# Written-out attention with a ring of five gathered pieces, and wide seam transfers in an image convolution

## The chip, the cores and the metric

The kernel runs on one core of one Trainium2 chip. The metric is the device time of one execution in microseconds. Three runs of the kernel before took 10638.6, 10671.41 and 10678.61 us; the median is 10671.41 us. Everything is in fp32.

The engines are named as the profile names them: PE is TensorE (PEld its weight load), DVE is VectorE, ACT is ScalarE, POOL is GpSimd, SP is the queue that issues most DMA transfers.

## The reference, cut to what matters

The input `x` has the shape (4, 96, 256, 256): batch B, channels C, rows H, columns W. Two layers are applied, each as `x = x + layer(groupnorm(x))`.

Layer 0 is an attention over windows of 8 x 8 pixels. There are 4096 windows with 64 positions each. Every window is given three neighbour windows by a similarity of pooled values:

```
w = softmax(sim_score, axis=-1)                     # (4096, 3)
neighbors = xw[sim_index]                           # gather of whole windows
context = einsum('nk,nkpc->npc', w, neighbors)      # weighted sum of three windows
q = xw @ Wq + bq;  k = context @ Wk + bk;  v = context @ Wv + bv
attn = softmax(einsum('npc,nqc->npq', q, k) * scale)
out = (einsum('npq,nqc->npc', attn, v) + lepe) @ Wp + bp   # lepe: depthwise 3x3 in the window
```

Layer 1 projects to two branches (`xc`, `z`), puts a depthwise 3x3 convolution over the whole image and a SiLU on `xc`, runs a scan over the 65536 pixels in both directions, normalises over the channels, gates with `silu(z)` and projects back.

## The kernel before, in words

The kernel is a row of stages. Each has its own buffers and semaphores and ends with a barrier over all engines: setup of weights, image statistics, choice of the neighbours (`top_windows`), window convolution (`window_convs`), attention (`attend`), projection (`project_in`), image convolution (`image_convs`), two scans (`scan_pass`) and the output (`norm_gate_out`). Within a stage, each engine has its own program in a fixed order; semaphores are the only coupling. The order is written by hand.

**Attention.** A unit is 16 windows, so there are N = 256 units. A turn is 8 units (128 windows), T = 32 turns. While the units of turn i are computed, the weighted sum of neighbour windows (`d_mix`, 128 windows on the partitions) is made for a turn to come. It is made in quarters h = 0 to 3 of the 6144 values of a window. Each quarter needs three gathered pieces j = 0, 1, 2 of 128 x 1536 values (768 KB). GpSimd issues the gathers (L990, `gather`) into the ring `near_in`; ScalarE multiplies piece 0 with its weight (L846, `weigh`); VectorE adds pieces 1 and 2 (L927, `add_near`). The ring has `RING = 4` slots, so a piece may be issued once the piece four before it is used. Mixing is done in the steps k = 6, 7 (h = 0, 1) and k = 0, 1 of the next turn (h = 2, 3), as `mixed` says. In the steps k = 2 to 5, TensorE transposes the finished sum (L752, `cross`) and ScalarE copies it to `d_cx` (L852).

The rows that a gather fetches are listed in `every`, which VectorE fills once (L909) for all turns. GpSimd copies three columns of it into one of two lists `idx` ahead of piece 0 of each quarter (L978, `list_rows`). This copy waits until both additions of the quarter two before are done.

In each step, TensorE makes queries (L741), values (L761), scores (L774), turns the probabilities (L784) and applies them (L795). VectorE takes the maximum (L942), subtracts it (L944), adds the attention result to the partial sum (L955), takes statistics (L960), sums (L966) and inverts (L968). GpSimd multiplies the exponentials with the inverse (L1016), once a unit. L795 of unit n-1 waits for L955 of unit n-2. VectorE's order in a mixing step is: L927 (j = 1), L942, L944, L955, L960, L927 (j = 2), L966, L968.

`units` drives the steps. The first two turns and the last two are written out; the 28 turns between are a loop of 14 passes with two turns each, where waits and addresses are computed from a register.

**Image convolution.** Channels are handled one at a time. SP loads a channel of `xc` (two transfers of 512 KB, L1221) to 128 partitions and stores the result to `u` (four transfers of 256 KB, L1226). The vertical taps are a banded matrix product within blocks of 64 rows. The rows at the seams of these blocks (3 cuts per image) come out of a second product, `seam(i)`, once per group of 6 channels (16 groups), TensorE L1323 and ScalarE L1367. Its input `seam_x` has 96 partitions. Before, the partitions are ordered (image, row, channel), and POOL loads them at the start of the stage in 48 transfers (4 images x 4 rows x 3 cuts), each over 6 partitions with 16 groups x 1 KB in every partition (L1267). The results `seam_u` are stored by SP in 24 transfers (L1257), each from 6 partitions, after all other stores of the stage have landed.

**Projection and output.** Both read small weights (`w["inw"]`, `w["centre"]`, `w["mean"]`, `w["wo"]`, `w["onwb"]`, `w["scale"]`) that the setup stage loads (L116) and that stay in SBUF throughout.

Of the kernel before, what the change touches and what calls it, by code (L numbers as in the profile page):

```python
# [29 lines left out]
def unit_constants():  # L30
# [4 lines left out]
    for t in range(9):  # L35
# [3 lines left out]
        for w in range(2):  # L39
# [3 lines left out]
    seams = np.stack([np.kron(np.eye(B), np.kron(np.eye(4, k=1 - dy)[:, 1:3], np.eye(SEAM))) for dy in range(3)],  # L43
                     axis=1).astype(np.float32)
# [43 lines left out]
def setup_weights(core, w):  # L88

    nc, d = core.nc, core.d  # L90
    with core.stage() as k:
# [16 lines left out]
            (w["group"][:], d["group"]), (w["centre"][:], d["centre"]), (w["mean"][:], d["mean"]),  # L108
            (w["inw"][:], d["in_w_t"]), (w["wo"][:], d["wo_t"]),
            (w["onwb"][:], d["onwb"]), (w["scale"][:], d["scale_w"]),  # L110
# [444 lines left out]
def attend(core, w, stats, nbr_w, nbr_i, gscale, gbias):  # L555
# [20 lines left out]
    RING = 4  # L576
# [8 lines left out]
    with core.stage() as k:  # L585
# [13 lines left out]
        every = k.sb("d_every", [128, T, QUARTERS, TOPK], U32)  # L599
        idx = k.sb("d_idx", [128, 2, TOPK], U32)  # L600
# [19 lines left out]
        every_set, idx_set, weighed, summed, crossed, kept = (  # L620
            k.sem("d_" + n) for n in ("every_set", "idx_set", "weighed", "summed", "crossed", "kept"))
        got = [k.sem(f"d_got{s}") for s in range(RING)]

        def wait(eng, sem, value):
            if not isinstance(value, int) or value > 0:
# [30 lines left out]
        def within(t):  # L656
            return not isinstance(t, int) or 1 <= t < T

        def turned_before(k, i):

            count = (i + 1) * TURNS + 4 * min(max(k - FIRST, 0), 4)
            return min(count, T * TURNS) if isinstance(count, int) else count

        def piece(h, j):
            return (h * TOPK + j) % RING

        def piece_landed(t, h, j):
            return t * (QUARTERS * TOPK // RING * 16) + ((h * TOPK + j) // RING * 16 + 16)

# [16 lines left out]
        with nc.Block() as block:  # L686
# [41 lines left out]
            def _(pe):  # L728
# [17 lines left out]
                def cross(t, e):  # L746

                    if e == 0:
                        pe.wait_ge(summed, t * (2 * QUARTERS) + (2 * QUARTERS + 4))
# [77 lines left out]
                units(step)(pe)  # L827

            @block.scalar
            def _(act):  # L830
                nc.scalar.preload_act_table(ACT.Exp)

                def set_current(t, side):

                    nc.scalar.copy(gbcur[:, side:side + 1], biases[:, bass.ds(t, 1)] if not isinstance(t, int) else
                                   biases[:, t:t + 1])
                    nc.scalar.activation(gcur[:, side, :], w["g"][:], ACT.Copy,
                                         scale=scales[:, bass.ds(t, 1)] if not isinstance(t, int) else
                                         scales[:, t:t + 1]).then_inc(cur_set, 1)

                def weigh(t, h):

                    wait(act, crossed, t * TURNS)
                    act.wait_ge(got[piece(h, 0)], piece_landed(t, h, 0))
                    core.apart(act)
                    nc.scalar.activation(quarter(h), near_in[:, piece(h, 0), :], ACT.Copy, scale=nbr_w[:, t, 0:1]  # L846
# [18 lines left out]
                def step(n, k, i, side, live):  # L865
# [33 lines left out]
                    if k == 1 and (not isinstance(n, int) or 0 <= n < N - BODY):  # L899
                        set_current(i + 1, 1 - side)  # L900

                units(step)(act)

            @block.vector
            def _(dve):
                nc.vector.memset(at[:], 0.0)
                nc.vector.memset(cx[C:C + 1, :, :, :], 1.0).then_inc(ones, 1)
                for h in range(QUARTERS):
# [1038 lines left out]
```

## Time and profile before

| | us |
|---|---|
| median of three runs | 10671.41 |
| the profiled execution | 10668.65 |
| its span (first to last instruction) | 10666.9 |
| attention units, first to last | 2639 to 5083 |
| projection | up to 6050 |
| image convolution | 6050.9 to 6855.4 |

Busy in the whole span: PE 85%, DVE 63%, ACT 56%, POOL 31%; the mean granted TensorE clock is 0.927 of full. A span counts from the first to the last instruction. Times of rows are microseconds from the start of the span unless marked ns. "DMA share" is the time that the packets took over the time of 16 DMA engines; it says how occupied the engines are, not how much they move, which is the GB/s beside it. Where a row says "<-", the engine sat idle until the thing behind the arrow was done; "issue" means that the profile shows nothing it waited for.

### The profile page before, as it was taken

Reading aid. Unit: us, or ns where it says so; the run is one execution under the profiler, and the core shown is the slowest. Engines: PE = TensorE matmul, PEld = TensorE weight load, DVE = VectorE, ACT = ScalarE, POOL = GpSimd, SP = SyncE. Lnnn points to the kernel's source line nnn. Section 1 sums busy time; section 2 is a strip of 40 time slices with the busy share of each in tenths; the row PEclk is TensorE's granted clock in tenths of the full one; section 3 lists DMA queues with packets and bytes.
Section 4 is the critical chain, followed back from the end, with each engine's and each line's share of the span. In section 5 each row is a group of like instructions: output and inputs, shape, how many; then the busy total and the mean of one; then the engine's idle time right before and its main releaser. Section 6 shows DMA issues by size and latency. Waiting matters only on the chain. (4 is left out here: it accounts for less than half of the span.)

```text
span 10666.9 us, 141682 instructions
## 1 busy us (share of the span) xinstructions
PE 9018.5 (85%) x45522; PEld 4870.8 (46%) x45522; DVE 6713.5 (63%) x7204; ACT 5960.9 (56%) x7223; POOL 3294.2 (31%) x2004
## 2 busy tenths in 40 slices
PE   0477878885888898888899788699998999899999
PEld 0335656564777777777333233233332333333333
DVE  8993433434666666666433233399998999755555
ACT  7734454543555555555233234488886777555555
POOL 0000000001332333332000100177776777544444
PEclk9987878787989999999999899899999999999999
DMA  9606675756777777877799999655546777799999
GB/s 225 157 12 177 165 188 155 193 153 197 234 249 238 248 247 240 252 237 215 255 334 332 251 288 311 213 177 177 177 166 247 263 262 263 230 292 275 279 276 273
DMA packets 994767, 2432.02 MB, mean 228 GB/s; under 512 B 461181, under 2 KB 660893, under 8 KB 834717
## 3 DMA queue, kind: packets, MB, share of 16 engines
q1 hardware_dynamic: 525734, 1919.47, 58.8%
q0 software_dynamic: 73472, 407.44, 11.8%
q10 hardware_dynamic: 395264, 100.67, 4.5%
q8 instruction: 245, 4.01, 0.2%
q14 instruction: 52, 0.43, 0.0%
HBM read 1518.97 MB, written 908.33 MB: 228 GB/s over the span
## 5 line engine op out<-in xcount | busy, mean ns | idle before, releaser
L1618 POOL TENSOR_TENSOR s_db<-s_dl,s_ui 128x1024 f32<-128x1024 f32 x384 | 910.0, 2370 | 827.0 <-DVE s_dl L1656 827.0
L1612 POOL TENSOR_TENSOR s_acc<-s_yt,s_acc 128x1024 f32<-128x1024 f32 x384 | 909.0, 2367 | 501.3 <-DVE s_yt L1651 256.7
L1645 DVE TENSOR_TENSOR_SCAN s_hs<-s_da,s_hs,s_p_b 128x1024 f32<-128x1024 f32 x384 | 900.7, 2346 | 40.2 <-ACT s_da L1561 0.5
L1826 POOL TENSOR_TENSOR o_gt<-o_tn,o_zi 96x1024 f32<-96x1024 f32 x256 | 602.9, 2355 | 840.7 <-DVE o_tn L1809 840.7
L1506 PE MATMUL s_p_c<-s_xd,s_pick 128*128 128x512 f32 x1536 | 753.2, 613 | 16.2
L1506 PE MATMUL s_p_d<-s_xd,s_wdt 128*128 128x512 f32 x1536 | 736.5, 602 | 7.5 <-DVE s_dl L1656 5.8
L795 PE MATMUL d_p_o<-d_at,d_vt 128*96 128x128 f32 x4096 | 575.3, 301 | 192.2 <-DVE d_pr L955 178.6
L1156 DVE TENSOR_SCALAR p_xo<-p_px,p_bcur 96x1024 f32<-96x1024 f32 x256 | 327.6, 1280 | 580.4 <-PE p_pz L1126 545.2
L1807 DVE TENSOR_TENSOR o_tn<-o_p_y,o_rs 96x1024 f32<-96x1024 f32 x256 | 312.4, 1220 | 583.5 <-ACT o_rs L1783 583.5
L1342 PE MATMUL v_pc<-v_xi,v_band 64*64 64x512 f32 x4608 | 520.7, 601 | 169.3 <-issue 113.4
L795 PEld LDWEIGHTS d_p_o<-d_at,d_vt 128*96 128x96 f32 x4096 | 533.0, 184 | 220.9 <-issue 200.7
L1171 ACT ACTIVATE p_zo<-p_pz,p_bcur 96x1024 f32<-96x1024 f32 x256 | 283.4, 1110 | 626.2 <-DMA mid_zs<-p_zo 416.9
L927 DVE SCALAR_TENSOR_TENSOR d_mix<-d_near,nbr_w,d_mix 128x1536 f32<-128x1536 f32 x256 | 489.8, 1913 | 226.5 <-DMA d_near<-mid_xg,d_idx 187.0
L527 PE MATMUL l_pt<-w_ident,l_xn 96*128 96x96 f32 x2048 | 385.0, 364 | 291.8 <-ACT l_xt L416 237.4
L761 PEld LDWEIGHTS d_p_v<-w_wvp,d_cx 96*128 96x128 f32 x4096 | 540.1, 199 | 176.9 <-issue 137.2
L501 POOL DMA_DIRECT2D mid_part<-l_xr x128 | 65.1, 508 | 1726.1 <-DVE l_xr L490 1573.3
L1016 POOL TENSOR_TENSOR d_ex<-d_ex,d_rs 128x512 f32<-128x512 f32 x256 | 288.5, 1127 | 994.3 <-DVE d_rs L968 992.7
L761 PE MATMUL d_p_v<-w_wvp,d_cx 96*128 96x96 f32 x4096 | 563.6, 282 | 29.3 <-ACT d_vt L877 29.3
L490 DVE TENSOR_TENSOR l_xr<-l_pw,l_xr 96x512 f32<-96x512 f32 x512 | 351.5, 687 | 364.2 <-PE l_pw L512 364.2
L741 PE MATMUL d_p_t<-d_xw,d_gcur 96*97 96x512 f32 x1024 | 522.6, 635 | 57.5 <-issue 53.6
L872 ACT ACTIVATE d_tq<-d_p_t,d_gbcur 97x1024 f32<-97x1024 f32 x256 | 285.3, 1114 | 483.6 <-PE d_p_t L741 481.2
L990 POOL DMA_INDIRECT d_near<-mid_xg,d_idx x384 | 473.7, 1233 | 264.8 <-POOL d_idx L978 99.1
(182 smaller groups left out, 19671.3 us busy)
## 6 DMA issues: line engine op xcount, KB each, us to landing
s_ui<-mid_u SPq DMA_DIRECT2D x384, 512.0 KB, 4.4
a_x<-in_x SPq DMA_DIRECT2D x128, 768.0 KB, 9.6
l_xr<-in_x SPq DMA_DIRECT2D x128, 768.0 KB, 7.5
mid_xg<-l_xn ACTq DMA_DIRECT2D x128, 768.0 KB, 7.2
mid_part<-l_xr POOLq DMA_DIRECT2D x128, 768.0 KB, 6.9
d_pr<-mid_part SPq DMA_DIRECT2D x128, 768.0 KB, 5.4
d_xw<-in_x SPq DMA_DIRECT2D x128, 768.0 KB, 5.6
mid_x<-d_pr SPq DMA_DIRECT2D x128, 768.0 KB, 4.6
```

The costliest lines, as they stand in the source:

```text
L527: mm = nc.tensor.transpose(pt[g % 2][:, i * C:(i + 1) * C], xn[:, g // GPR % NS, 2 * pair:2 * pair + 2, :].rearrange("c n s -> c (n s)"), ...
L741: mm = nc.tensor.matmul(p_t[:, h * 512:(h + 1) * 512], gcur[:, (side + k // BODY) % 2, :], row[:, lo:lo + 8], start=True, stop=True)
L761: mm = nc.tensor.matmul(p_v[:, j * C:(j + 1) * C], windows(k, lo, lo + 2, side)[0:C].rearrange("c n s -> c (n s)"), w["wvp"][:], start=Tru ...
L795: mm = nc.tensor.matmul(p_o[:, 2 * j:2 * j + 2, :, :].rearrange("c n r k -> c (n r k)"), vt[:, k % 2, j, :], at[:, k % 2, 2 * j:2 * j + 2, ...
L927: nc.vector.scalar_tensor_tensor(quarter(h), near_in[:, piece(h, j), :], nbr_w[:, t, j:j + 1], quarter(h), ALU.mult, ALU.add).then_inc(sum ...
L990: pool.indirect_dma_start(near_in[:, piece(h, j), :], None, near[:], bass.IndirectOffsetOnAxis(idx[:, h % 2, j:j + 1], 0)).then_inc(got[pi ...
L1342: mm = nc.tensor.matmul(pc[j % 2 * GROUPS + 2 * t + r][64 * h:64 * h + 64], band[lines, j % 2, dx, :], xi[lines, j % SLOTS, t, 2 * h:2 * h ...
L1506: mm = nc.tensor.matmul(to[:, h * MM:(h + 1) * MM], lhs[rows, h, :], xd[rows, s % 2, :], start=True, stop=True)
L1612: nc.gpsimd.tensor_tensor(to, yt[:, g, :], to, ALU.add).then_inc(added, 1)
L1618: nc.gpsimd.tensor_tensor(db[:, m, :], dl[:, m, :], ui[:, ss, gg, :], ALU.mult).then_inc(gained, 1)
L1645: nc.vector.tensor_tensor_scan(hs[:, m % 4, r], da[:, m % 2, r], p_b[:, r], hs[:, (m + 1) % 4, last:last + 1], ALU.mult, ALU.add).then_inc ...
L1826: nc.gpsimd.tensor_tensor(gt[:, kk % 4, :], tn[:, kk % 2, :], zi[:, slot(kk), half(kk)], ALU.mult).then_inc(gated, 1)
```

## The change

**Attention.** `units` writes all 256 units out, so there is no loop and each wait is a constant. The ring has five slots, and `piece` and `piece_landed` number the pieces over all turns. GpSimd's copy of the list goes: VectorE computes the three row numbers of a quarter straight into one of three lists, 128 x 3 values, after the second addition of the quarter three before. The table `every` goes. Gathers are issued one piece further ahead in GpSimd's order.

**Image convolution.** The partitions of `seam_x` are ordered (channel, image, row). POOL loads a group's three cuts in three transfers over 96 partitions, 48 in all; groups 0 and 1 at the start, group g + 2 once group g has left ScalarE. POOL also stores each group's results after the main stores of that group have landed: 6 transfers (3 cuts x 2 rows) from 24 partitions, 96 in all. The matrices `seams` and `seam_taps` are reordered to match.

**Weights.** Seven small constants are loaded by the stages that use them instead of by the setup; `wp1` lives in SBUF up to the window convolution only.

```diff
-    RING = 4
+    RING = 5
+    LISTS = 3
...
         def units(step):
-            def over(eng):
-                for j in range(-2, 2 * BODY):
-                    step(j, j % BODY, j // BODY, j // BODY % 2, lambda m: m >= 0)
-                with eng.Fori(1, T // 2 - 1) as ii:
-                    for odd in range(2):
-                        for k in range(BODY):
-                            i = ii * 2 + odd
-                            step(i * BODY + k, k, i, odd, lambda m: True)
-                for j in range(N - 2 * BODY, N + 3):
-                    step(j, j % BODY, j // BODY, j // BODY % 2, lambda m: m < N)
+            def over():
+                for j in range(-2, N + 3):
+                    step(j, j % BODY, j // BODY, j // BODY % 2, lambda m: 0 <= m < N)
             return over
...
+                def list_rows(part):                       # VectorE
+                    t, h = divmod(part, QUARTERS)
+                    nc.vector.tensor_scalar(idx[:, part % LISTS, :], nbr_i[:, t, :], float(QUARTERS), float(h),
+                                            ALU.mult, ALU.add).then_inc(idx_set, 1)
...
                 def add_near(t, h, j):
...
+                    part = t * QUARTERS + h
+                    if j == 2 and part + LISTS < T * QUARTERS:
+                        list_rows(part + LISTS)
...
-                def list_rows(t, h):                       # GpSimd
-                    pool.wait_ge(summed, t * (2 * QUARTERS) + (2 * h + 2))
-                    nc.gpsimd.tensor_copy(idx[:, h % 2, :], every[:, t, h, :]).then_inc(idx_set, 1)
+                def freed(t, h, j):
+                    before = (t * QUARTERS + h) * TOPK + j - RING
+                    if before >= 0:
+                        part, of = divmod(before, TOPK)
+                        if of == 0:
+                            pool.wait_ge(weighed, part + 1)
+                        else:
+                            pool.wait_ge(summed, 2 * part + of)
...
-                        gather_ahead(t, h * TOPK + 5)
-                        gather_ahead(t, h * TOPK + 6)
+                        gather_ahead(t, h * TOPK + (RING + 1))
+                        gather_ahead(t, h * TOPK + (RING + 2))
                     (L1016)
-                        gather_ahead(t, h * TOPK + 7)
+                        gather_ahead(t, h * TOPK + (RING + 3))
...
-                for b in range(B):                         # image convolution, GpSimd
-                    for r in range(4):
-                        for cut in range(CUTS):
-                            first = (b * 4 + r) * SEAM
-                            pool.dma_start(seam_x[first:first + SEAM, :, cut, 1:W + 1],
-                                           by_group(xc)[:, :, b, 62 + 64 * cut + r, :]).then_inc(seam_in, 16)
+                def load(g):
+                    for cut in range(CUTS):
+                        first = 62 + 64 * cut
+                        pool.dma_start(seam_x[:, g, cut, 1:W + 1],
+                                       xc[g * SEAM:(g + 1) * SEAM, :, first:first + 4, :]).then_inc(seam_in[g % 2], 16)
+                load(0)
+                load(1)
+                for g in range(NS):
+                    pool.wait_ge(seam_acted, len(CUT_PARTS) * (g + 1))
+                    if g + 2 < NS:
+                        load(g + 2)
+                    for s in range(SLOTS):
+                        pool.wait_ge(u_out[s], (2 * g + 3) * (16 * B))
+                    for cut in range(CUTS):
+                        for r in range(2):
+                            pool.dma_start(u[g * SEAM:(g + 1) * SEAM, :, 63 + 64 * cut + r, :].rearrange(
+                                               "c b w -> b c w"),
+                                           seam_u[r * B * SEAM:(r + 1) * B * SEAM, g, cut, :]).then_inc(seam_out, 16)
+                pool.wait_ge(seam_out, 16 * 2 * CUTS * NS)
```

## Rows read from the trace of the kernel before

**Rows 1.** Windows: stretch, length, busy time per engine, PE clock, DMA share, GB/s.
```profile
2639.00:5083.00 2444.00, 2168.24 (x20142) 1801.66 (x20143) 1620.62 (x2009) 1392.40 (x2198) 755.11 (x736) 0.92 0.77 239
...
6054.00:6165.00 111.00, 23.29 (x144) 7.59 (x144) 10.36 (x50) 7.60 (x12) 26.04 (x45) 0.59 1.13 83
6175.00:6790.00 615.00, 548.80 (x4596) 212.92 (x4592) 216.49 (x1054) 250.10 (x398) 0.00 (x0) 1.00 1.01 313
6800.00:6850.00 50.00, 0.00 (x0) 0.00 (x0) 0.00 (x0) 0.00 (x0) 0.00 (x0) 0.50 0.30 45
```

**Rows 2.** Windows of L1016, four mixing steps each; POOL busy, PE clock, DMA share, GB/s.
```profile
2693.59:2735.51 41.92, 4.22 (x4) 0.88 0.94 297
...
2924.79:2973.26 48.47, 4.22 (x4) 0.79 0.83 263
...
3163.33:3204.04 40.71, 5.56 (x4) 0.92 0.95 307
...
4248.88:4292.91 44.03, 5.05 (x4) 0.88 0.93 289
...
4944.36:4988.72 44.36, 5.12 (x4) 0.88 0.83 251
2771.00:4988.72 2217.72, 259.16 (x228) 0.92 0.79 245
```

**Rows 3.** Waits in 2639 to 5083: total us, times, longest us.
```profile
PE d_p_o L795 <- DVE d_pr L955: 177.1, 104, 5.6
DVE d_mix L927 <- DMA d_near<-mid_xg,d_idx: 162.5, 77, 8.4
...
ACT d_mix L846 <- DMA d_near<-mid_xg,d_idx: 121.5, 43, 8.4
...
PE d_p_t L741 <- issue: 53.6, 13, 5.7
```

**Rows 4.** DMA in 2700 to 5000: packets, MB, share; issue to landing in us.
```profile
q0 software_dynamic: 51261, 279.97, 35.1%
...
d_near<-mid_xg,d_idx POOLq DMA_INDIRECT x354, 9.5
```

**Rows 5.** Groups by form in 2630 to 5090: busy us, mean ns, idle before.
```profile
L927 DVE SCALAR_TENSOR_TENSOR d_mix<-d_near,nbr_w,d_mix 128x1536 f32<-128x1536 f32 x246 | 471.7, 1917 | 191.4 <-DMA d_near<-mid_xg,d_idx 166.0 <-ACT d_mix L846 24.9 <-issue 0.3
...
L968 DVE RECIPROCAL d_rs<-d_sm 128x8 f32<-128x8 f32 x254 | 51.6, 203 | 8.8
L978 POOL COPY d_idx<-d_every 128x3 uint32 x112 | 20.9, 187 | 450.7 <-DVE d_mix L927 450.7
```

**Rows 6.** The instructions on d_mix: duration min/median/max in ns.
```profile
L927 DVE SCALAR_TENSOR_TENSOR d_mix<-d_near,nbr_w,d_mix x256: 1795/1817/3374, 2583.3 to 4986.0; 128x1536 f32<-128x1536 f32 x128
```

**Rows 7.** Timeline of POOL and SP at the convolution's ends: start, us, what.
```profile
6051.50 28.54 POOL L1267 DMA_DIRECT2D v_seam_x<-mid_xc  x48 [952.79 <-POOLq L85]
...
6053.84 61.16 SPq L1221 DMA_DIRECT2D v_xi<-mid_xc  x8
...
6800.29 48.55 SPq L1257 DMA_DIRECT2D mid_u<-v_seam_u  x24
6855.40 0.38 SPq L1458 DMA_DIRECT2D s_wx<-in_scan_x  x1
```

**Rows 8.** DMA queues in 6060 to 6160, then in 6800 to 6850.
```profile
q0 software_dynamic: 3483, 4.34, 61.1%
q1 hardware_dynamic: 3954, 3.91, 52.6%
...
q1 hardware_dynamic: 2332, 2.25, 30.0%
```

**Rows 9.** DMA issues in 5980 to 6850: count, KB each, us to landing.
```profile
v_xi<-mid_xc SPq DMA_DIRECT2D x192, 512.0 KB, 6.2
mid_u<-v_uo SPq DMA_DIRECT2D x384, 256.0 KB, 5.3
...
v_seam_x<-mid_xc POOLq DMA_DIRECT2D x48, 96.0 KB, 48.5
mid_u<-v_seam_u SPq DMA_DIRECT2D x24, 96.0 KB
```

More of the change, by code:

```diff
@@ L826, in _ @@
                     cross(0, e)
-                units(step)(pe)
+                units(step)()
             @block.scalar
@@ L833, in set_current @@
                 def set_current(t, side):
[L835 to L839, printed above, removed]
+                    nc.scalar.copy(gbcur[:, side:side + 1], biases[:, t:t + 1])
+                    nc.scalar.activation(gcur[:, side, :], w["g"][:], ACT.Copy, scale=scales[:, t:t + 1]
+                                         ).then_inc(cur_set, 1)
                 def weigh(t, h):
                     wait(act, crossed, t * TURNS)
-                    act.wait_ge(got[piece(h, 0)], piece_landed(t, h, 0))
+                    act.wait_ge(got[piece(t, h, 0)], piece_landed(t, h, 0))
                     core.apart(act)
-                    nc.scalar.activation(quarter(h), near_in[:, piece(h, 0), :], ACT.Copy, scale=nbr_w[:, t, 0:1]
+                    nc.scalar.activation(quarter(h), near_in[:, piece(t, h, 0), :], ACT.Copy, scale=nbr_w[:, t, 0:1]
                                          ).then_inc(weighed, 1)
@@ L897, in step @@
                         weigh(t, h)
-                    if k == 1 and (not isinstance(n, int) or 0 <= n < N - BODY):
+                    if k == 1 and 0 <= n < N - BODY:
                         set_current(i + 1, 1 - side)
-                units(step)(act)
+                units(step)()
             @block.vector
@@ L1019, in step @@
                     if t is not None and h < QUARTERS - 1:
-                        gather_ahead(t, h * TOPK + 7)
+                        gather_ahead(t, h * TOPK + (RING + 3))
                     if k == FIRST + 3:
                         gather_ahead(i + 2, RING)
-                units(step)(pool)
+                units(step)()
 HALF = 1024
@@ L1675, in norm_gate_out @@
         eps = k.sb("o_eps", [C, 1])
+        centre, mean, wo = (k.sb("o_" + n, [C, C]) for n in ("centre", "mean", "wo"))
+        onwb, scale = k.sb("o_onwb", [C, 2]), k.sb("o_scale", [C, 1])
         p_y = [k.ps(f"o_p_y{i}", [C, HALF]) for i in range(2)]
@@ L1718, in tiles @@
                             load_x(t + SLOTS - 1, last)
+                for to, src in ((centre[:], d["centre"]), (mean[:], d["mean"]), (wo[:], d["wo_t"]),
+                                (onwb[:], d["onwb"]), (scale[:], d["scale_w"])):
+                    sp.dma_start(to, src).then_inc(consts, 16)
                 for s in range(SLOTS):
@@ L1927, in arrays @@
     cw, cbias = a["L1_conv_conv_w"].reshape(C // SEAM, SEAM, 9), a["L1_conv_conv_b"].reshape(C // SEAM, SEAM)
-    out.update(seam_taps=f(np.tile(cw.transpose(1, 0, 2), (4 * B, 1, 1))), seam_cb=f(np.tile(cbias.T, (2 * B, 1))))
+    out.update(seam_taps=f(np.repeat(cw.transpose(1, 0, 2), 4 * B, axis=0)), seam_cb=f(np.tile(cbias.T, (2 * B, 1))))
     out.update(scan_weights(a))
```

124 lines of the change are left out of this document (52 added, 72 removed).

## The prediction, made blind

> **What bounds the kernel now.** I read the windows by stage first [rows 1]. The attention stage (2639 to 5083 us) is TensorE's at 89% busy with DMA at 0.77. The convolution stage has DMA share 1.01 and 313 GB/s from 6175 to 6790, every engine below 90%. Two stretches of it are different. From 6054 to 6165 the DMA engines are fully occupied and move only 83 GB/s; from 6800 to 6850 no engine computes and 45 GB/s move. The reader is to see that "share 1.13" there is not throughput. The stages that the change leaves alone (statistics, window convolution, both scans) are taken as they are.
>
> **Attention: what sets a turn.** A turn is eight units, 77.8 us in the mean (228 units in 2217.72 us [rows 2]). Steps 2 to 5 transpose the mixed windows and keep TensorE full. Steps 6, 7, 0, 1 mix gathered pieces; there VectorE runs two L927 additions a step and is the limiter: TensorE's L795 waits for L955 [rows 3]. I cut the 30 groups of those four steps at the starts of L1016, the POOL normalisation, which runs once a unit [rows 2] (30 such rows; those of the extremes stand there). They alternate. The 14 that hold no end of a loop pass last 40.7 to 44.0, mean 42.1 us; the 15 that hold a pass's start or end last 44.4 to 48.5, mean 46.0. The group ahead of the loop, already written out, has 41.9. So straight-line code reaches the 42.1.
>
> **Term 1, passes of the loop.** 15 x (46.0 - 42.1) = 59 us go. The wait view says it another way: L741 found nothing to run 13 times, 53.6 us together [rows 3]; behind such a gap the granted clock is lower (0.79 to 0.85 of full in those groups against 0.88 to 0.92) [rows 2], a mean of its two levels, 1.2 and 2.4 GHz. The written-out group also had to have its instructions fetched, and kept the pace. What is late next is the gather: in the groups without a pass's end DMA is at 0.94 already. Ends of this term: 0 (waits for gathers fill the time) and 59.
>
> **Term 2, five ring slots.** Piece p is issued when piece p-5 is used, not p-4: one third of a mixing step earlier. VectorE waited 162.5 us and ScalarE 121.5 us for gathers in 77 and 43 waits [rows 3]; a gather lands 9.5 us after issue [rows 4]. But it is also bandwidth: 42.1 x 0.94 = 39.6 us of DMA work in a group. One more piece loaded ahead moves one gather into the turning steps, which have room: 35.1% of 2300 us over 354 gathers is 2.3 us of all DMA engines [rows 4]. The floor is then 37.3 us, so the term lies between 30 x 4.8 = 144 us and, if the earlier issue collides with the row loads of SP, a loss of 0.5 a turn, 15 us. I take 1 us a turn, 30 us, near the low end, because DMA leaves so little room there.
>
> **Term 3, row lists by VectorE.** POOL's copy of 128x3 takes 187 ns [rows 5]; VectorE's nearest small row is the reciprocal, 203 ns [rows 5]. Four a turn in the steps that VectorE limits: 30 x 4 x 0.2 = 24 us, or 0 where VectorE waits for a piece anyway. I take 18. On POOL the copy goes and with it the 0.81 us to the gather behind it. POOL's L1016 may start 1 us earlier, but it stands in none of the long waits [rows 3]; I take 0. L927 takes 1.80 us at best and up to 3.37, where it overlaps L1016 [rows 6]; all of this is 246 x (1917 - 1800) ns = 29 us [rows 5], and in the written-out group it was as large as anywhere at 41.9 us. So I take no change.
>
> Attention: 59 + 30 - 18 = 71 us less, a turn of 75.4 us for 77.8.
>
> **Convolution: start.** 48 seam loads of 96 KB, six partitions each, are queued at once at 6051.5 [rows 7]. Until they have landed the main stream starves: from 6060 to 6160, 4.34 MB of POOL's queue and 3.91 MB of SP's [rows 8]. At 313 GB/s the latter is 12.5 us, so the seam loads take 87 of these 100 us. At the end 24 stores, also six partitions each, go 2.02 us apart for 48.55 us [rows 7], after all computing.
> Both streams move about 45 GB/s (4.34 MB in 100 us; 2.25 MB in 50) [rows 1, 8], in opposite directions and on different queues. What they share is six partitions. The change loads 96 partitions at a time in pieces of 4 KB of DRAM, two groups ahead and the rest during the loop, and stores from 24 partitions after each group.
> The Trainium skill (SBUF — State Buffer, Door 1: The DMA port swizzle) says that four neighbouring partitions share a DMA port of some 27 GB/s. Six partitions are two ports, an estimate of 54 GB/s, and the two rows agree with it within a fifth; 24 partitions would be six ports.
>
> **Term 4.** With full-rate seam transfers the stage is bound by bytes: 384 x 256 KB + 192 x 512 KB + 48 x 96 KB + 24 x 96 KB + 0.7 MB of constants [rows 9] = 209.1 MB; at 313 GB/s, 668 us. Add 3 us ahead of the first main load, 10 us from the last main store to the last seam store (one landing of 5.3 us and, for the narrower seam store, another), and the 6.5 us from the last seam issue to the next stage (6848.9 to 6855.4) [rows 7, 9]: 687.5 us. Now it is 804.5 us, from 6050.9, 0.6 us ahead of the seam loads, to 6855.4. Gain 117 us. POOL's waits queue nothing that TensorE needs soon: load g+2 is issued ahead of the wait for the stores of g, and a group lasts about 40 us. Ends: 127 (no tail) and 29 (rival B).
>
> **Term 5, weights.** A constant's issue takes SP 0.38 us [rows 7]. Seven leave the setup: -2.7. Five come ahead of the last stage's first load: +1.9, one ahead of the projection: +0.4. Together -0.4; ends -3 and +5 if their landing is waited for.
>
> **Sum.** 71 + 117 + 0 = 188. The profiled execution took 10668.65 us; the median of the runs is 10671.4, so the same to 0.03%. 10668.65 - 188 = 10481 us.
>
> **Rivals.**
> B, the seam rows are dear in DRAM, not in SBUF. Their rows lie 256 KB and 1 MB apart in DRAM before and after the change; nothing in the profile separates that from the partitions. The 87 us, 14 us of them real bytes, then come back inside the loop, which has no spare DMA. Stage: 201.3 MB / 313 = 643, + 94 for all 48 loads (87 x 4.72 / 4.34), + 16 for the stores (share 0.30 for 50 us, over 2.25 of 2.36 MB), + 2 constants, + 20: 775 us, a gain of 29. Time 10569. Against it: the same 45 GB/s for stores, which are writes at a quarter of that pitch. The Trainium skill (DMA: Bandwidth & Descriptors, Latency and other measured facts) lets the rate fall with the row pitch in HBM, 207 GB/s at 512 KiB, 164 at 2 MiB, 103 at 4 MiB; no row here separates the two, and B is what that rule would bring if it holds for these rows.
> C, attention gives nothing. Every group of four settles at 44.0, the slowest without a pass's end [rows 2], and the index operations cost their 24. Groups: 15 x 2.0 won, 15 x 1.9 lost. Time 10668.65 + 24 - 117 = 10576. For it: 0.94 of DMA. Against: 14 groups with mean 42.1, and the written-out one.
> D, slower: each seam transfer freezes the main stream. 48 loads at 2.1 us (100 / 48) and now 96 stores, four times as many, at 2.02 us are 295 us in a loop at share 1.01; stage 643 + 295 + 22 = 960, time 10668.65 - 71 + 156 = 10753. It decides from (804.5 - 643 - 22 + 71) / 144 = 1.46 us a transfer. Against: a store has a quarter of the bytes, and four times the partitions of before.
> E, the ring takes up nearly all gather waits: groups at 38.5. 30 x 3.6 = 108 in place of 30: 10403. The granted clock would then stay high in attention.
> That the change does not do what it says would show as B: the transfers as narrow as before.
>
> **How the numbers follow.** Forecast 0.61 (own range 10440 to 10530), B 0.10, C 0.10, B and C together 0.05 (10668.65 + 24 - 29 = 10664, no change), D 0.04, E 0.10. The range reaches from E to C: 10400 to 10590. The runs spread by 0.4%, so 0.5%, 53 us, is what a measurement can tell from no change. Faster: forecast, B, C, E = 0.91; same 0.05; slower 0.04.
>
> **What would show it.** Starts of L1016: all groups of four near 41, none at 46, L741 without gaps of 4 us. Gather waits of VectorE and ScalarE below 200 us together for 284. L927 beside a VectorE index operation of 0.1 to 0.2 us. In the convolution 300 GB/s from its 10th microsecond, TensorE at work until some 15 us before the next stage, the stage 680 to 700 us long. The forecast is wrong if the convolution's rate inside the loop falls below 290 GB/s, or groups of four stay above 43.

## The result, and the profile after

The changed kernel takes 10336.36 us (median of four runs, 10330.0 to 10341.88) where the kernel before, run beside it, took 10666.1. The ratio is 0.9694, with a 95% interval of 0.9674 to 0.9714: 326 us or 3.1% faster. I had forecast 10481 with a range of 10400 to 10590. The direction was right; the gain was nearly twice the forecast, and the time is below the range.

The two profiled executions differ by 335 us of span. The table compares stages, each from its first SP load to the first of the next (for the projection, the first load of its main data).

| stage | before, us | after, us | difference | forecast |
|---|---|---|---|---|
| setup | 13.2 | 10.3 | -3 | -2.7 |
| statistics, choice of neighbours | 771.7 | 762.6 | -9 | 0 |
| window convolution | 1767.6 | 1753.2 | -14 | 0 |
| attention | 2578.4 | 2404.9 | -174 | -71 |
| projection | 919.1 | 915.6 | -4 | +0.4 |
| image convolution | 804.5 | 675.2 | -129 | -117 |
| both scans, output | 3811.5 | 3809.2 | -2 | +1.9 |

First the windows of the changed kernel's L1009, which is L1016 of before: the shortest group of four mixing steps (35.1 us), one of 36.6, the longest (42.3), and all 228 units. Half of the 30 groups last 38.2 to 38.4 us. The columns are length, POOL busy, PE clock, DMA share, GB/s.

```profile
2735.78:2770.89 35.11, 6.32 (x4) 1.00 0.93 305
...
3237.17:3273.80 36.63, 5.56 (x4) 0.95 0.95 307
4458.81:4501.15 42.34, 4.20 (x4) 0.84 0.94 293
2735.78:4789.86 2054.08, 278.06 (x228) 0.97 0.84 264
```

A turn is 2054.08 / 28.5 = 72.1 us, for 77.8 before [rows 2]. Groups of four have a mean of 38.1 us in place of 44.1, and nothing is left of the alternation between 42.1 and 46.0; the longest is 42.3, where it was 48.5. The clock of these stretches was 0.78 to 0.92; now it is 0.95 to 1.00 in 23 of 30.

Waits of the attention stage, 2612 to 5000 us, cut to TensorE's for the output product and those for gathers (total us, times, longest us):

```profile
PEld d_p_o L786 <- ACT d_at L875: 142.4, 98, 2.1
...
PE d_p_o L786 <- ACT d_at L875: 127.2, 103, 1.3
...
PE d_p_o L786 <- DVE d_pr L952: 66.8, 25, 4.5
...
DVE d_mix L921 <- DMA d_near<-mid_xg,d_idx: 53.4, 34, 5.5
...
ACT d_mix L835 <- DMA d_near<-mid_xg,d_idx: 28.6, 19, 2.6
```

Against [rows 3], gather waits fell from 284 to 82 us, and TensorE's wait for VectorE's addition from 177.1 to 66.8. The largest wait of the output product (L786, L795 before) is now the one for ScalarE's copy of the turned probabilities (L875), 127.2 us. Before it was

```profile
PE d_p_o L795 <- ACT d_at L886: 11.1, 9, 1.3
```

So a chain within the unit has become a limiter, as the last experiment confirms.

VectorE's groups in the same stretch (busy us, mean ns, idle before):

```profile
L921 DVE SCALAR_TENSOR_TENSOR d_mix<-d_near,nbr_w,d_mix 128x1536 f32<-128x1536 f32 x243 | 461.6, 1899 | 69.9 <-DMA d_near<-mid_xg,d_idx 53.4 <-ACT d_mix L835 16.2
...
L901 DVE TENSOR_SCALAR d_idx<-nbr_i 128x3 uint32<-128x3 uint32 x119 | 18.7, 157 | 0.0
```

The list costs 157 ns of VectorE, within the 0.1 to 0.2 that I gave it. Of the signs that I had named for attention, the gaps of 4 us ahead of the queries and the groups at 46 are gone, and the gather waits are below 200; the groups, though, are not near 41 but 3 us shorter.

The windows of the image convolution (length, busy of PE, PEld, DVE, ACT, POOL, then PE clock, DMA share, GB/s) begin 2.5 us into the stage and end at 6520, 2.8 us ahead of the next one:

```profile
5850.00:5860.00 10.00, 1.58 (x8) 0.61 (x12) 4.01 (x20) 0.00 (x0) 1.77 (x4) 0.50 1.06 289
5860.00:5960.00 100.00, 92.94 (x788) 35.34 (x780) 34.58 (x168) 41.51 (x66) 10.43 (x18) 0.98 0.97 305
5960.00:6500.00 540.00, 478.02 (x3951) 184.19 (x3950) 187.64 (x916) 214.73 (x342) 66.24 (x114) 0.99 1.01 319
6510.00:6520.00 10.00, 0.00 (x0) 0.00 (x0) 0.00 (x0) 0.25 (x1) 3.42 (x6) 0.59 0.37 96
```

The stretch of 111 us at 83 GB/s and the tail of 50 us at 45 GB/s [rows 1] are gone. Only six stores are left at the end: they start at 6514.75 and take 3.42 us to issue.

### The profile page after: what moved, and what is told of

Same layout as the page of the kernel before. It is cut to its first block and busy times, and to the rows that moved or that the text cites. A ratio compares the mean times of both kernels' runs of the same rounds, so it can differ in the third digit from the quotient of the medians.

```text
span 10332.0 us, 136944 instructions
## 1 busy us (share of the span) xinstructions
PE 8920.6 (86%) x45522; PEld 4796.4 (46%) x45522; DVE 6715.6 (65%) x7328; ACT 5954.5 (58%) x7223; POOL 3322.8 (32%) x1972
## 5 line engine op out<-in xcount | busy, mean ns | idle before, releaser
L786 PE MATMUL d_p_o<-d_at,d_vt 128*96 128x128 f32 x4096 | 535.4, 288 | 194.0 <-ACT d_at L875 127.2
L986 POOL DMA_INDIRECT d_near<-mid_xg,d_idx x384 | 451.6, 1176 | 623.7 <-DVE d_mix L921 491.4
L1009 POOL TENSOR_TENSOR d_ex<-d_ex,d_rs 128x512 f32<-128x512 f32 x256 | 309.3, 1208 | 1001.9 <-DVE d_rs L963 999.5
L786 PEld LDWEIGHTS d_p_o<-d_at,d_vt 128*96 128x96 f32 x4096 | 494.2, 173 | 220.8 <-ACT d_at L875 142.4
L921 DVE SCALAR_TENSOR_TENSOR d_mix<-d_near,nbr_w,d_mix 128x1536 f32<-128x1536 f32 x256 | 485.2, 1895 | 103.2 <-DMA d_near<-mid_xg,d_idx 69.2
L1782 ACT ACTIVATE o_rs<-o_p_v,o_eps 96x1024 f32<-96x1024 f32 x256 | 284.1, 1110 | 435.5 <-PE o_p_v L1746 435.5
```

The lines of the kernel that those rows point to most:

```text
L786: mm = nc.tensor.matmul(p_o[:, 2 * j:2 * j + 2, :, :].rearrange("c n r k -> c (n r k)"), vt[:, k % 2, j, :], at[:, k % 2, 2 * j:2 * j + 2, ...
L921: nc.vector.scalar_tensor_tensor(quarter(h), near_in[:, piece(t, h, j), :], nbr_w[:, t, j:j + 1], quarter(h), ALU.mult, ALU.add).then_inc( ...
L986: pool.indirect_dma_start(near_in[:, piece(t, h, j), :], None, near[:], bass.IndirectOffsetOnAxis(idx[:, mine, j:j + 1], 0)).then_inc(got[ ...
```

## The experiments

All times are medians; ratios are against the kernel before, run on the same chip. Attention and convolution are the stages of the profiled execution. The attention stage of kernels whose attention is untouched lay between 2557 and 2586 us (the seams alone, the weights alone, the dense narrow loads, and before), so a difference of 15 us between two single profiles says little. That holds for the 12 us of the first experiment, whose ratio has 1 in its interval.

| kernel | time | ratio, interval | attention | convolution |
|---|---|---|---|---|
| changed | 10336.4 | 0.9694, 0.9674 to 0.9714 | 2404.9 | 675.2 |
| units written out alone | 10666.0 | 0.9990, 0.9978 to 1.0002 | 2566.2 | 795.2 |
| lists by VectorE alone, loop kept | 10686.6 | 1.0026, 1.0013 to 1.0038 | 2596.6 | 789.5 |
| written out and lists by VectorE | 10613.8 | 0.9954, 0.9936 to 0.9972 | 2520.5 | 800.7 |
| changed, ring of four | 10457.2 | 0.9805, 0.9782 to 0.9827 | 2516.9 | 680.8 |
| changed, lists worked out by GpSimd | 10411.9 | 0.9752, 0.9735 to 0.9769 | 2460.2 | 680.8 |
| changed, list copied by GpSimd | 10378.3 | 0.9725, 0.9710 to 0.9740 | 2422.3 | 681.6 |
| wide seams alone | 10554.6 | 0.9887, 0.9871 to 0.9904 | 2561.4 | 682.0 |
| weights alone | 10645.7 | 0.9974, 0.9960 to 0.9988 | 2557.4 | 794.5 |

**The loop alone.** `units` as in the change; ring of four, GpSimd's copied lists, seams and weights as before.

```diff
-                with eng.Fori(1, T // 2 - 1) as ii: ...
+                for j in range(-2, N + 3):
+                    step(j, j % BODY, j // BODY, j // BODY % 2, lambda m: 0 <= m < N)
```

> The kernel before with one edit: all 256 attention units written out (ring of four, lists by GpSimd, narrow seams stay). Theory of the prediction: the 15 groups of mixing steps with a pass's end fall from 46.0 us to the 42.1 of the others, 59 us off the stage, total near 10607. Rival 'gather waits fill it': DMA is at 0.94 in these groups, they settle at 44 or more, under 20 us gained. Rival 'the loop form cost more than its ends' (registers, restarts felt in the steps after): groups fall below 41 in all 30, over 90 us gained.

Measured: 10666.0, 12 us of attention. Groups with and without an old pass's end became alike, 43.2 and 42.2 us, yet the turn only went from 77.6 to 77.1 us (28 whole turns). From the starts of the normalisation, step 0 lost the pause (14.41 to 10.99 us in the mean), and steps 1, 2 and 7 grew (9.82 to 11.16, 7.32 to 8.00, 9.32 to 10.23): 2.9 of the 3.4 us came back at once. VectorE's row shows one place where it went:

```profile
L920 DVE SCALAR_TENSOR_TENSOR d_mix<-d_near,nbr_w,d_mix 128x1536 f32<-128x1536 f32 x245 | 499.2, 2037 | 193.6 <-DMA d_near<-mid_xg,d_idx 177.3 <-ACT d_mix L839 16.2
```

The waits for gathers hardly changed (177.3 us on VectorE, 89.8 on ScalarE), and an addition became 120 ns longer than in [rows 5].

**The ring alone.** `RING = 4` in the changed kernel.

> The changed kernel with the ring set back to four slots. Theory 'the fifth slot is the undersized term': mixing groups return from 38.1 us to 41 to 42, the attention stage is 90 to 120 us longer than in the changed kernel, total near 10440. Rival 'moving the lists off GpSimd did it': groups stay below 39.5, total within 40 us of the changed kernel's 10336.

Measured: 10457.2 for 10336.4. The fifth slot is worth 118 us by the ratios, and 112 in the attention stage (2516.9 to 2404.9). I had given it 30. The edit also takes the gathers back to their old place in GpSimd's order. No run has five slots without the other edits, so 112 is what the slot gives last.

Where it goes is seen in one turn of each kernel, the mixing steps and then the turning steps (length, POOL busy, PE clock, DMA share, GB/s). First four slots, then five:

```profile
2819.49:2860.62 41.13, 4.20 (x4) 0.96 0.94 296
2860.62:2893.00 32.38, 4.19 (x4) 1.00 0.71 211
```

```profile
2804.51:2842.81 38.30, 5.58 (x5) 0.96 0.95 305
2842.81:2876.40 33.59, 4.18 (x4) 1.00 0.74 217
```

Over 28 turns the mixing steps keep their DMA share (0.938 and 0.946) and shrink from 41.2 to 38.2 us, as 0.61 of the 12.11 MB that they moved goes to the turning steps (6.86 to 7.47 MB) and the rate rises from 294 to 301 GB/s. A gather is 0.79 MB. So the slot moves most of one gather a turn to where DMA has room. A share that stays at 0.94 fits steps that the DMA engines bound; no run takes that bound away alone.

**The seams alone.** The convolution of the change in the kernel before.

> The kernel before with one edit: wide seam transfers in the image convolution. Expected by the prediction's term 4: convolution stage from 804.5 to 675 to 690 us, total near 10540; the stages ahead of the convolution as before, the window convolution 1767 us. If the 14 us that the window convolution lost in the changed kernel are drift between executions, this kernel may show them too; if they come from the moved weights, it may not.

Measured: 10554.6; the stage 682.0 for 804.5, 123 us.

**The lists on GpSimd.** Two kernels. In the first, GpSimd works the list out by a multiply-add; in the second, VectorE works it out and GpSimd copies it, as before.

```diff
+                        nc.gpsimd.tensor_scalar(idx[:, mine, :], nbr_i[:, t, :], float(QUARTERS), float(h), ...)   # first
+                        nc.gpsimd.tensor_copy(idx[:, mine, :], made[:, mine, :]).then_inc(idx_set, 1)              # second
```

> The changed kernel with the row lists computed by GpSimd ahead of piece 0 of each quarter, as before, ring of five. Theory of term 3 as predicted (lists on VectorE cost 18 us): attention 10 to 20 us shorter than in the changed kernel. Theory 'ring is all, lists cost nothing': within 5 us. Rival 'the copy held GpSimd's queue and with it L1016 and the gathers': 30 us or more longer, groups above 39.5.

> The changed kernel, ring of five and all units written out; VectorE still works out each row list, and GpSimd copies it (128x3) before the first gather of a quarter, as it did before the change. Theory 1 (the copy stands ahead of a gather on GpSimd, and the hand-over between them delays it): attention 2425 to 2445 us for 2404.9, time 10355 to 10375. Theory 2 (what the run with GpSimd's own lists lost, 75 us, was its 924 ns operation, not the place of the list): time 10336 to 10345. Theory 3 (the whole 55 us of attention belong to the list standing on GpSimd at all): 10385 to 10400.

Measured: 10411.9 and 10378.3. The copy and its hand-over cost 17 us of attention (33 us by the ratios); GpSimd's own multiply-add costs 38 more. Each stands ahead of a gather on GpSimd. The multiply-add is not a longer operation by itself (ns, shortest, median, longest):

```profile
L977 POOL TENSOR_SCALAR d_idx<-nbr_i x128: 193/198/2841, 2522.5 to 4812.7; 128x3 uint32<-128x3 uint32 x128
L989 POOL COPY d_idx<-d_made x128: 182/197/2823, 2549.9 to 4788.0; 128x3 uint32<-128x3 uint32 x128
```

Its median is 198 ns and the copy's 197, but 38 of the 128 multiply-adds took 1.0 to 2.8 us, and 9 of the copies; each of these overlaps an addition of VectorE. In the kernel before no copy took more than 206 ns. Why the multiply-add meets additions so much more often isn't shown.

**The lists in the loop, and in straight-line code.** The loop kept with VectorE's lists, and written out with them; both with a ring of four, narrow seams and early weights.

```diff
-                    nc.gpsimd.tensor_copy(idx[:, h % 2, :], every[:, t, h, :]).then_inc(idx_set, 1)
+                    if j == 2:
+                        list_rows(t + 1, h)        # VectorE, behind the second addition
```

> The kernel before with its loop, its ring of four and its narrow seams; the only change is that VectorE works out each row list in the loop and GpSimd copies nothing. Theory 1 (the list on GpSimd delays gathers, loop or not): attention 2578 to about 2530 us, time about 10620. Theory 2 (as I predicted: VectorE is the limiter and pays for its lists): 10685 to 10695. With the lists off GpSimd the loop term can be read against the ring-of-four run, whose attention took 2516.9: if the loop's passes cost their 59 us only once the gathers are prompt, this one stays near 2565 to 2575; if they cost nothing, it comes to 2517.

> The kernel before with the attention written out and the row lists by VectorE, three lists ahead; ring of four, narrow seams and the early weights stay. Beside the run with only the units written out (attention 2566, time 10666) it shows the lists alone in straight-line code. Theory 1 (in straight-line code the list leaving GpSimd is worth 40 to 50 us, in the loop it was a loss): attention 2515 to 2530, time 10615 to 10630. Theory 2 (the 49 us that the ring-of-four run had over the one written out came from where its buffers lie, since its weights were loaded later): attention 2555 to 2570, time 10655 to 10670.

Measured: in the loop the lists cost 18 us of attention and 28 us by the ratio; in straight-line code they gain 46 us (2566.2 to 2520.5), 38 by the ratios. Put the other way, writing out is worth 12 us with GpSimd's lists and 76 with VectorE's. So each of the two edits needs the other. The loop's lists also read their place from a register, so that run does not show the place of the lists alone. With the lists on VectorE in the loop, groups with a pass's end stay at 46.1 us, those without at 42.4; written out they are 41.0 and 41.6.

**Half of each gather.** Three kernels in which a gather brings only the rows of 64 partitions.

```diff
-                    pool.indirect_dma_start(near_in[:, piece(h, j), :], None, near[:],
-                                            bass.IndirectOffsetOnAxis(idx[:, h % 2, j:j + 1], 0)
+                    pool.indirect_dma_start(near_in[0:64, piece(h, j), :], None, near[:],
+                                            bass.IndirectOffsetOnAxis(idx[0:64, h % 2, j:j + 1], 0)
```

> The kernel before with the attention written out, and each gather brings only the rows of partitions 0 to 63 (the other half of each piece is left out; all computing stays). With the loop's counterpart it measures what the passes of the loop cost when gathers are prompt. Theory 1 (my term of 59 us is real, and late gathers took its place when the loop was written out alone): attention at least 45 us below the counterpart's, which itself is little below 2578; about 2470 for 2530. Theory 2 (there was never a gain in the passes, GpSimd's and VectorE's overlap takes it): within 15 us of the counterpart.

> The kernel before, loop and all, and each gather brings only the rows of partitions 0 to 63 (the other half of each piece is left out; all computing stays). Theory 1 (gather waits of 284 us cost the loop version some 30 to 60 us on the path; the groups of four with a pass's end stay 4 us longer than the others): attention 2520 to 2545. Theory 2 (bandwidth was no limit, only the order of issue): 2570 to 2580.

> The changed kernel with a ring of four pieces, and each gather brings only the rows of partitions 0 to 63 (the other half of each piece is left out; all computing stays). Theory 1 (the fifth slot pays because a gather takes 8 us whatever its bytes, so it must be issued earlier): attention 2475 to 2500, well above the 2404.9 of the ring of five with all bytes; time 10410 to 10445. Theory 2 (bytes limit the gathers, as the prediction's bound had it): attention at or below 2410, time 10340 or less.

Measured: loop 10668.6 (attention 2575.9), written out 10601.2 (2525.8), changed kernel with a ring of four 10423.9 (2476.4). In the loop, half the bytes gain nothing, as theory 2 had it, though the gather waits fall. Written out, they are worth 40 us, and the loop term then reads 50 us, near the 59 of my term 1. In the third kernel half of all gathered bytes give 41 us at a ring of four; the fifth slot with all bytes gives 112. What a gather costs is seen in the DMA view of 2700 to 5000 (the queue's packets, MB, share; then issue to landing), the loop with half rows:

```profile
q0 software_dynamic: 28480, 140.01, 27.7%
d_near<-mid_xg,d_idx POOLq DMA_INDIRECT x356, 8.2
```

and the changed kernel in 2700 to 4800:

```profile
q0 software_dynamic: 49843, 272.19, 37.2%
...
d_near<-mid_xg,d_idx POOLq DMA_INDIRECT x344, 11.5
```

Half the bytes take 8.2 us from issue to landing in place of 9.5 [rows 4], and the share falls only from 35.1% to 27.7%. With five slots a gather takes longer, 11.5 us, and is waited for far less.

Halving the bytes did not halve the work of the DMA engines: from these rows and [rows 4], a packet of the gathers' queue took 358 ns in the mean where it had taken 252, and one of a 6 KB row 443 ns for 282. In the mixing steps the engines were still occupied to 0.83 in the loop and 0.91 and 0.92 in the other two. A group of the third kernel:

```profile
2808.24:2848.04 39.80, 4.19 (x4) 0.92 0.92 220
```

So these runs show that bytes alone do not set a group's length. They do not separate the delay of a gather from the occupancy of the engines, and the small gain from half the bytes is no proof that DMA has room there. Why rows to 64 partitions take longer each is open.

**The weights alone.**

> The kernel before; the only change is that the in-projection's and output's weights are loaded in their own stages. Theory 1 (the windows convolution gains by it, through where its buffers then lie or what is loaded ahead of it): its stage 1768 to about 1750 us and the statistics 5 us less, time about 10645. Theory 2 (as predicted, nothing; the shorter stage belongs to something else): 10666.

Measured: 10645.7, interval 0.9960 to 0.9988, so 13 to 43 us faster, where I forecast 0.4 faster. The window convolution took 1754.6 us. It took 1747 to 1755 us in all nine kernels with the weights moved, and 1768 to 1777 in all eight with early weights. In 800 to 2500 us one row differs clearly, first of before, then with the weights moved:

```profile
mid_xg<-l_xn ACTq DMA_DIRECT2D x127, 768.0 KB, 7.2
```

```profile
mid_xg<-l_xn ACTq DMA_DIRECT2D x126, 768.0 KB, 5.2
```

The same store lands 2 us sooner, as it does in all nine (5.1 or 5.2 us, for 7.2 to 7.4 in the eight). So the moved weights bring the difference; why is open: the edit moves every buffer behind the weights to another address, and I made no run that moves addresses alone.

**The seam transfers: width, rows or timing.** First the wide loads all queued at the start of the stage, then the narrow loads of before reading other data of the same size from one dense stretch of DRAM in place of the seam rows, then the wide stores all behind the last main store.

```diff
+                for g in range(NS):
+                    load(g)                                # wide, at once
...
-                                           by_group(xc)[:, :, b, 62 + 64 * cut + r, :]).then_inc(seam_in, 16)
+                                           xc[b * 12 + r * 3 + cut, 0, 62:62 + NS * SEAM, :].rearrange(
+                                               "(c g) w -> c g w", g=NS)).then_inc(seam_in, 16)
```

> The changed kernel; all 48 seam loads of 96 partitions are queued at the start of the convolution, as the narrow ones were. Theory 1 (the width of the transfer sets its rate): seam bytes come at 250 to 300 GB/s, the start is 12 to 20 us in which the main stream shares, and the stage stays within 5 us of 675. Theory 2 (their rows are dear in DRAM, or it was the timing that helped): the start is again a stretch of about 90 us with little main data, and the stage takes 740 to 765, the time 10400 to 10425.

> The kernel before; its 48 narrow seam loads, six partitions each, take their 96 KB from one dense stretch of DRAM in place of rows 256 KB apart (the seam columns hold other data for it). Theory 1 (the partitions set the 45 GB/s): the first 100 us of the convolution again move about 83 GB/s with the engines full, stage 795 to 805, time 10655 to 10670. Theory 2 (the rows' pitch in DRAM sets it): the start moves 250 to 300 GB/s, stage 715 to 730, time 10580 to 10600.

> The changed kernel; the 96 seam stores from 24 partitions all go behind the last main store. Theory 1 (24 partitions give each store of 24 KB four times the old rate, so the tail is bound by GpSimd's issue, about 1 us each or less): a tail of 60 to 100 us, as these are four times as many stores as before, stage 735 to 775, time 10395 to 10435. Theory 2 (they cost 2.02 us each wherever they stand, my rival D's price): a tail of 194 us, stage about 865, time about 10525.

Measured: 10353.1 with a stage of 692.5 us, between the two theories; 10664.7 with 798.7; 10392.5 with 728.9. The window of the first 20 us of the wide loads at once:

```profile
5843.00:5863.00 20.00, 7.61 (x48) 2.50 (x48) 4.09 (x20) 1.80 (x3) 20.00 (x37) 0.59 1.07 259
```

and of the first 111 us of the narrow loads from dense DRAM:

```profile
6067.00:6178.00 111.00, 23.16 (x147) 7.39 (x148) 10.37 (x50) 7.59 (x12) 26.25 (x45) 0.59 1.13 90
```

The dense rows leave the slow stretch as it was (90 GB/s for 83 [rows 1]), while 96 partitions bring 259 GB/s, about half of it the main loads, with the images 256 KB apart in DRAM as before. So for the loads the width of the transfer was the cause. Their later place is worth 17 us of the 129, in which TensorE's wait for all 48 loads ahead of the first seam product is counted too. The third kernel's tail, POOL's timeline and the window of 50 us in it:

```profile
6513.65 54.74 POOL L1266 DMA_DIRECT2D mid_u<-v_seam_u  x96 [85.83 <-DMA mid_u<-v_uo]
```

```profile
6513.00:6563.00 50.00, 0.00 (x0) 0.00 (x0) 0.00 (x0) 0.00 (x0) 49.35 (x87) 0.50 0.17 43
```

96 wide stores take 54.74 us at a DMA share of 0.17: they leave GpSimd one after another, 0.57 us each, and the DMA engines are mostly idle. The 24 narrow ones took 48.55 us [rows 7]. For the stores the gain is therefore all in their place, 54 us of stage (728.9 to 675.2): within the loop they are hidden, at the end they would cost slightly more than the narrow ones did.

**A faster version.** The largest wait of TensorE's output product is now for ScalarE's copy. In the steps that transpose nothing, TensorE can compute the next unit's queries in this wait.

```diff
-                    if live(n + 2):
+                    if live(n + 2) and n + 2 not in early:
                         make_queries(n + 2, k + 2, i, side)
...
+                    if not more and live(n + 3):
+                        early.add(n + 3)
+                        make_queries(n + 3, k + 3, i, side)
                     if live(n - 1):
                         apply(n - 1, k - 1)
```

> The changed kernel; in the steps that do not transpose mixed windows TensorE computes the next unit's queries ahead of the output product, in the wait for ScalarE's copy of the turned weights. Theory 1 (that wait, 127 us of TensorE in 120 such steps, is what limits these steps now): groups of four 38.1 to 35 to 36.5 us, attention 2330 to 2370, time 10265 to 10305. Theory 2 (VectorE, with about 8.5 us of work in a step of 9.5, or the gathers limit them): attention 2395 to 2405, time 10330 to 10340.

Measured: 10249.1, ratio 0.9621 with an interval of 0.9600 to 0.9642; attention 2306.0 us. By the ratios that is 78 us below the changed kernel and 404 below the kernel before. Its 228 units:

```profile
2731.06:4704.63 1973.57, 276.18 (x228) 0.98 0.87 274
```

and some of its waits between 2600 and 4900 us:

```profile
ACT d_at L879 <- PE d_p_a L775: 80.4, 60, 3.4
DVE d_mix L925 <- DMA d_near<-mid_xg,d_idx: 42.1, 35, 5.4
PE d_p_o L786 <- DVE d_pr L956: 23.2, 24, 1.8
PEld d_p_o L786 <- ACT d_at L879: 21.2, 46, 1.4
```

The matmuls' wait for the copy is down to 2.5 us from 127.2, the weight load's to 21.2 from 142.4, and a turn takes 69.2 us for 72.1. The copy itself now waits for TensorE's turning (80.4 us, 5.6 in the changed kernel). So that wait did limit these steps. The gain in attention, 99 us, is beyond both theories' figures.

## Why the prediction was wrong

The forecast was 188 us and the profiled executions differ by 335. By its own terms:

**Term 2, the ring, is the step that failed.** It was 30 us and measured 112. The step reads "I take 1 us a turn, 30 us, near the low end, because DMA leaves so little room there". The mechanism around it was right: one more piece loaded ahead moves a gather into the turning steps, and the floor worked out from that was 37.3 us a group. The groups went to 38.1 in the mean, close to that floor, with the DMA share of the mixing steps at 0.94 to 0.95 on either side of the edit. What I had wrong is what a full DMA says of the slot's price. As the slot takes work out of the steps where DMA is full, the full DMA spoke for the high end of the term and not for the low one. The slot gave 3.0 us in the mixing steps (41.2 to 38.2) and 0.4 in the turning steps of each turn. The floor itself was not hard either: the shortest group takes 35.1 us, as the bytes of a group are not fixed. It moved 305 GB/s x 35.11 us = 10.7 MB, while the group of [rows 2] with 0.94 moved 297 x 41.92 = 12.5 MB. My upper end for the term, 144 us, did hold the measurement. Rival E put the groups at 38.5 us and the time at 10403, with a chance of 0.10; it is the nearest of what I wrote and still 67 us too long.

**Term 1, the passes, had the right size only where something else changed too.** Of 59 us the run that writes the units out alone shows 12, not clear of zero; with half of each gather 50; with the lists off GpSimd 76. The chain "straight-line code reaches the 42.1" was right for the groups (42.2 and 43.2), but steps 1, 2 and 7 grew by nearly what the pause had cost. That the gathers caught up in the pause fits this and is not shown by itself. Rival C's mechanism is in part what that run shows, with groups of 42.7 us in the mean for its 44.0.

**Term 3, the lists, had the wrong sign in the changed code.** I had 18 us of cost, and in straight-line code the lists gain 46. The step that missed is that I let the copy's place ahead of the gather count for nothing: "On POOL the copy goes and with it the 0.81 us to the gather behind it", priced at 0. The change takes that 0.81 us and the copy's 0.19 out of the way of a gather that is waited for. In the loop the stage grew by 18 us, as forecast, but additions were 120 ns longer in that run too (2040 ns for 1917), so the agreement may be luck, and why the loop turns the sign is open. Terms 1 and 3 together were 41 and measured 58, so most of the error is not theirs; that they come so near is luck, as the first gave 47 us less than forecast where it stood alone, and the second had the wrong sign behind it.

I had also said that the additions would not change. In the changed kernel they did not (1899 ns for 1917), but in the written-out run they did (2037). With the additions between 2700 and 4900 us sorted by their overlap with GpSimd's normalisation, an addition takes 1.80 us in all these kernels where it overlaps none, and 2.47 on average where it does in the written-out kernel (85 of 231), for 2.15 before (77 of 229). 120 ns x 245 = 29 us of longer additions may have taken part of what the end of the loop should have given. The Trainium skill (SBUF — State Buffer, SBUF: two separate sides) says that a VectorE operation with two SBUF inputs and a GpSimd operation that reads SBUF hold one port pair in turn, each for its whole instruction. The trace agrees in kind: the longest addition of the changed kernel is 3.36 us, 1.56 over the one that stands alone, and the normalisation takes 1.1 to 1.2 us in the mean and up to 2.0. A gather's issue is not the cause: additions that overlap only that take 1.81 to 1.82 us (25 before, 20 in the written-out kernel).

**Term 4, the convolution, had the right mechanism for the loads.** 117 us forecast, 129 measured in the changed kernel and 123 alone. The stage takes 675.2 us, below the forecast 687.5 and the 680 to 700 named: all queues together run at 319 GB/s, not 313, and 209.1 MB at 319 are 655 us in place of 668. Rival B fell by the dense-row run and by the 259 GB/s of wide loads at once. What the Trainium skill says of the port swizzle (SBUF — State Buffer, Door 1: The DMA port swizzle) agrees with it: the pitch of the rows did not move that rate, and the number of partitions did. The same inference for the stores, from "What they share is six partitions", did not carry: stores from 24 partitions would not have shortened their tail, as the third run shows; being hidden did. That the forecast held there is luck, since the change does both, and what limited the narrow stores is open. Rival D's freeze does not appear, at 319 GB/s with 96 stores in the loop.

**Term 5, the weights, was wrong.** I forecast 0.4 us of gain; it is about 28 by the ratio of its run. That it comes with the edit is shown, its cause is not.

The terms close the sum. Ring +82 over the forecast, passes and lists +17, convolution +12, and the statistics, setup and window convolution 26 less what was forecast for the setup (3): 188 + 82 + 17 + 12 + 23 = 322 of 335 us. The rest is 4 us each in the projection, in the scans and output, and between the attention stages of the two ring-of-four kernels (2520.5 and 2516.9).

## What to carry to other kernels

A full DMA beside a wait for a transfer is no reason to price a ring's slot low: ask to which steps the transfer moves, and whether DMA has room in those. A run with half the bytes tests bandwidth only if the share falls with them; here it left the engines at 0.92. Edits that each remove a cause of lateness should not be priced one by one from the rows of before, as the first alone may give nothing (12 us, or a loss of 18) and both together 58. Once a stage's limiter has moved, read the waits again: a reorder in the program of TensorE that adds no work gave another 78 us.

## What the runs showed of the hardware that I had not expected

A gather of 64 rows of 6 KB lands 8.2 us after its issue and one of 128 rows after 9.5 us, while the packet of a row takes 443 ns in the first and 282 in the second. A GpSimd operation of 0.2 us on 128 x 3 values took up to 2.84 us where it overlapped an addition of VectorE. Transfers to six partitions are slow for the others too: in the first 100 us of the convolution the main loads' packets, 1 KB each, had 52.6% of 16 engines for 3954 packets [rows 8], 213 ns each. In the middle of the stage, 6300 to 6400 us of the kernel before, the row is

```profile
q1 hardware_dynamic: 32101, 31.41, 100.5%
```

which is 50 ns a packet. And loading small constants later moved a store in another stage from 7.2 to 5.2 us to landing, for a reason that stays open.
